# Moving the second token tile's projection ahead of the feed-forward loop, and giving the last tile's down projection other banks

### What does this kernel compute?

```python
x = L0_attn_x                                   # (8, 2048, 1024) float32
# attention block: LN, qkv, 16 heads of 64, causal, relative bias, projection, residual, LN
qkv = _layernorm(x) @ W_w.T + W_b
w = softmax(where(causal, -inf, q @ k.T / sqrt(1024)) + bias)
y = _layernorm(x) + (w @ v) @ proj_w.T + proj_b
x1 = x + _layernorm(_layernorm(y) * ln_g + ln_b)
# feed-forward block: ternary weights, 8-bit rows, INNER = 4096
def _bitlinear(x, w): return einsum('bsi,oi->bso', _act_quant(x), _weight_quant(w))
g = silu(_bitlinear(_layernorm(x1), w_gate)) * _bitlinear(_layernorm(x1), w_up)
out = x1 + _layernorm(_bitlinear(g, w_down))
```

### Which lines change?

Tile 0's rows and the projection's bias are loaded one head pair earlier, and tile 0's chain waits for these two alone, the other two constants only before the first norm. Three weight units move ahead of that chain. The projection of tile 1 moves from the first iteration into the last head pair, behind its group 26 of 40, and the first half of tile 1's chain (through its first layer norm) runs on VectorE between tile 0's rounding and the loop; its residual, scale and rounding stand earlier among the first iteration's products. The last tile's down accumulates in `ps_last`, which shares banks with nothing that tile 14's down uses and waits for the last gate and up instead; the last two transposes of `gq` and the loads of down weights are issued before the store of tile 14. The last tile is read out, added (on VectorE) and stored in two halves.

```diff
 SLOT, BEFORE, TURN = block_slots()
 MEAN_AT = (60, 116, 170)
 FIRST_PROJ = PER_PAIR * (NP - 1) + 6
-FIRST_CHAIN = 186
+FIRST_CHAIN = 189
 UP_AT = PER_PAIR * (NP - 1) + 6
+SECOND_PROJ = PER_PAIR * (NP - 1) + 26
...
             ps_u = [psum(m, f"ps_u{i}", [128, 512]) for i in range(2)]
             ps_dn = psum(m, "ps_dn", [128, D])
             ps_pj = [psum(m, f"ps_pj{i}", [128, 512]) for i in range(2)]
+        with ExitStack() as m:
+
+            ps_gu = psum(m, "ps_gu", [128, D])
+            ps_last = psum(m, "ps_last", [128, D])
 
         NSMALL = len(SMALL)
...
             for t in range(1, NT + 1):
                 transpose_gu(t - 1, 0)
                 transpose_gu(t - 1, 1)
+                transpose_gu(t - 1, 2)
+                if t == NT:
+                    transpose_gu(t - 1, 3)
+                    for i in range(4):
+                        load_down(8 * (t - 1) + i + 4)
+                    store_out(t - 2)
+                    break
                 if t >= 2:
                     store_out(t - 2)
-                transpose_gu(t - 1, 2)
                 for i in range(8):
                     if 8 * (t - 1) + i + 4 < 8 * NT:
                         load_down(8 * (t - 1) + i + 4)
...
                         load_x(t + 2)
                     if i == 5 and t + 1 < NT:
                         transpose_xq(t + 1)
-            store_out(NT - 1)
-            E.wait_ge(s_out, 16 * NT)
+            for h in range(2):
+                E.wait_ge(v_fin, h + 1)
+                E.dma_start(out=out[(NT - 1) * 128:NT * 128, h * 512:(h + 1) * 512], in_=ob[:, h * 512:(h + 1) * 512]
+                            ).then_inc(s_out, 16)
+            E.wait_ge(s_out, 16 * (NT + 1))
 
 
         def gpsimd_program(E):
...
                         rstd(0, mv2, rs2, v_mv2, p_rs2)
                     if 4 * hp + qd == 4 * NP - 1:
                         rstd(0, mv3, rs3, v_mv3, p_rs3)
+                        rstd(1, mv1, rs1, v_mv1, p_rs1)
                     normalize(4 * hp + qd)
                     if qd == 1 and hp >= 1 and hp + 1 < NP:
                         mask_bias(hp + 1)
...
                 if hp + 3 < NP:
                     E.wait_ge(t_sm, small_done(hp + 1, 3))
                     load_qk(hp + 3)
+                if hp == NP - 3:
+
+                    E.wait_ge(t_pv, PER_PAIR * (NP - 2))
+                    E.dma_start(out=xr[:], in_=x_in[0:128, :]).then_inc(l_first, 16)
+                    E.dma_start(out=pb_bc[:], in_=AP(projb_row.tensor, 0, [[0, 128], [1, D]])).then_inc(l_first, 16)
                 if hp == NP - 2:
 
                     E.wait_ge(t_sm, NSMALL)
-                    E.wait_ge(t_pv, PER_PAIR * (NP - 1))
-                    E.dma_start(out=xr[:], in_=x_in[0:128, :]).then_inc(l_first, 16)
-                    E.dma_start(out=pb_bc[:], in_=AP(projb_row.tensor, 0, [[0, 128], [1, D]])).then_inc(l_bc, 16)
                     E.dma_start(out=g_bc[:], in_=AP(lng_row.tensor, 0, [[0, 128], [1, D]])).then_inc(l_bc, 16)
                     E.dma_start(out=b_bc[:], in_=AP(lnb_row.tensor, 0, [[0, 128], [1, D]])).then_inc(l_bc, 16)
...
 
             def add_bias(t):
                 if t < NT:
-                    E.wait_ge(a_xpb, t)
+                    E.wait_ge(a_xpb, t - 1)
                     E.tensor_tensor(yb[:], yb[:], pb_bc[:], OP.add).then_inc(p_xpb, 1)
 
-            add_bias(1)
             for t in range(NT + 2):
                 if t >= 2:
                     rstd_out(t - 2)
+                if 2 <= t <= NT:
                     add_residual(t - 2)
                 if t + 1 < NT:
-                    rstd(t + 1, mv1, rs1, v_mv1, p_rs1)
+                    if t >= 1:
+                        rstd(t + 1, mv1, rs1, v_mv1, p_rs1)
                     rstd(t + 1, mv2, rs2, v_mv2, p_rs2)
                     rstd(t + 1, mv3, rs3, v_mv3, p_rs3)
                     add_bias(t + 2)
...
                         E.wait_ge(a_sm, NSMALL)
                         project(0, 0)
                         project(0, 1)
+                    if gg - LAG == SECOND_PROJ:
+                        project(1, 0)
+                        project(1, 1)
 
 
             def gate_up(t, k):
...
                 pi = 8 * t + i
                 E.wait_ge(l_wd[pi % 4], 16 * (pi // 4 + 1))
                 E.wait_ge(l_gt[i // 2], 16 * (t + 1))
-                if i == 0 and t:
+                to = ps_last if t == NT - 1 else ps_dn
+                if i == 0 and t == NT - 1:
+                    E.wait_ge(a_silu, 8 * NT)
+                    E.wait_ge(v_prod, 8 * NT)
+                elif i == 0 and t:
                     E.wait_ge(a_o, t)
                 for kc in range(4 * i, 4 * i + 4):
                     for fh in range(2):
-                        mm = E.matmul(ps_dn[:, fh * 512:(fh + 1) * 512], gq_fm[:, kc, :],
+                        mm = E.matmul(to[:, fh * 512:(fh + 1) * 512], gq_fm[:, kc, :],
                                       wd_sb[:, pi % 4, kc - 4 * i, fh * 512:(fh + 1) * 512],
                                       start=(kc == 0), stop=(kc == 31))
                 mm.then_inc(t_wd, 1)
...
                 for k in range(8):
                     if t < NT:
                         gate_up(t, k)
-                    if k < 2 and t + 1 < NT:
-                        if t == 0 and k == 0:
+                    if k < 2 and t >= 1 and t + 1 < NT:
+                        if t == 1 and k == 0:
                             E.wait_ge(p_o, 4 * NP)
                         project(t + 1, k)
                     if t == 1 and k == 1:
...
                 keep_values(t)
 
 
+            def norm_of_x(t):
+                own.inc(E.tensor_scalar(yb[:], xr[:], rsx[:, t:t + 1], nbx[:, t:t + 1], OP.mult, OP.add))
+                own.wait(E)
+                own.inc(E.tensor_tensor(yb[:], yb[:], pb_bc[:], OP.add))
+                own.wait(E)
+
             def add_proj(t, fh):
                 cols = slice(fh * 512, (fh + 1) * 512)
                 E.wait_ge(t_pj, 2 * t + fh + 1)
-                if t and fh == 0:
-                    E.wait_ge(p_xpb, t)
+                if t >= 2 and fh == 0:
+                    E.wait_ge(p_xpb, t - 1)
                 E.tensor_tensor(yb[:, cols], ps_pj[fh][:], yb[:, cols], OP.add).then_inc(v_y, 1)
 
             def row_stats(of, mv, done):
...
                 E.wait_ge(t_wd, 8 * t + 8)
                 if t:
                     E.wait_ge(p_rso, t)
-                row_stats(ps_dn, mvo, v_mvo)
+                row_stats(ps_last if t == NT - 1 else ps_dn, mvo, v_mvo)
 
 
             for u in range(U_EARLY, FIRST_CHAIN):
                 weight_unit(u)
-            E.wait_ge(l_first, 16)
-            E.wait_ge(l_bc, 48)
-            own.inc(E.tensor_scalar(yb[:], xr[:], rsx[:, 0:1], nbx[:, 0:1], OP.mult, OP.add))
-            own.wait(E)
-            own.inc(E.tensor_tensor(yb[:], yb[:], pb_bc[:], OP.add))
-            own.wait(E)
+            E.wait_ge(l_first, 32)
+            E.wait_ge(t_pv, PER_PAIR * (NP - 1))
+            norm_of_x(0)
             add_proj(0, 0)
             add_proj(0, 1)
             stats_y(0)
             weight_unit(FIRST_CHAIN)
+            E.wait_ge(l_bc, 32)
             norm_y(0)
             weight_unit(FIRST_CHAIN + 1)
             residual(0)
...
             own.inc(E.tensor_scalar(yb[:], yb[:], sx[:, 0:1], MAGIC, OP.mult, OP.add))
             own.wait(E)
             E.tensor_scalar(xq_tm[:], yb[:], MAGIC, None, OP.subtract).then_inc(v_xq, 1)
-            for u in range(FIRST_CHAIN + 3, NU):
-                weight_unit(u)
+
+            E.wait_ge(v_xq, 1)
+            E.wait_ge(l_xr, 16)
+            norm_of_x(1)
+            add_proj(1, 0)
+            add_proj(1, 1)
+            stats_y(1)
+            norm_y(1)
 
             for t in range(NT + 2):
                 nxt = t + 1 < NT
...
                     product(t, 0)
                 if t >= 2:
                     stats_out(t - 2)
-                if nxt:
+                if t == NT + 1:
+                    for h in range(2):
+                        cols = slice(h * 512, (h + 1) * 512)
+                        E.wait_ge(a_o, NT + h)
+                        E.tensor_tensor(ob[:, cols], ob[:, cols], x1(NT - 1)[:, cols], OP.add).then_inc(v_fin, 1)
+                later = t >= 1 and nxt
+                if later:
                     add_proj(t + 1, 0)
+                if t == 0:
+                    residual(1)
                 if t < NT:
                     product(t, 1)
                     largest(t, 0)
+                if t == 0:
+                    scale_x1(1)
                 if 1 <= t <= NT:
                     round_gu(t - 1, 2)
                 if t < NT:
                     product(t, 2)
-                if nxt:
+                if later:
                     add_proj(t + 1, 1)
                     stats_y(t + 1)
                 if 1 <= t <= NT:
...
                 if t < NT:
                     product(t, 3)
                     largest(t, 1)
```

(23 more changed lines are left out.)

### What does the profiler show before the change?

How to read it: one execution, slowest core, us unless ns; L and a number is a source line. 1 busy time by engine, 2 the same in 40 slices (tenths; PEclk the granted TensorE clock), 3 DMA queues, 4 the chain that set the end, 5 groups by cost and what they waited for, 6 DMA issues and landing times.

```text
span 1309.6 us, 24080 instructions; the slowest of 8 cores (1303.0 to 1309.6 us)
## 1 busy us (share of the span) xinstructions
PE 1230.8 (94%) x8070; PEld 498.6 (38%) x8070; DVE 799.3 (61%) x1120; ACT 603.9 (46%) x775; POOL 246.2 (19%) x388
## 2 busy tenths in 40 slices
PE   1999999999999999989999999999999999999975
PEld 0443333333333332233444444444444444444431
DVE  3565557699776774665467556656755775566430
ACT  1363878888787887822312322333133123223320
POOL 4331010111102111301212211220222122112102
PEclk9999999999999999998999999999999999999997
DMA  9999999976888878423575656557455655655453
GB/s 200 273 299 191 299 288 339 284 243 209 225 256 228 242 253 276 139 81 73 137 170 127 152 155 150 133 140 172 137 141 137 171 133 146 155 149 133 131 151 113
DMA packets 202824, 243.15 MB, mean 186 GB/s; under 512 B 92480, under 2 KB 166336, under 8 KB 202704
## 3 DMA queue, kind: packets, MB, share of 16 engines
q1 hardware_dynamic: 196128, 222.41, 60.4%
q0 software_dynamic: 5520, 14.99, 6.5%
q10 hardware_dynamic: 1056, 4.19, 1.0%
HBM read 212.38 MB, written 16.91 MB: 175 GB/s over the span
## 4 chain that ended last, share of the span: by engine, by line
PE 86%; DMA 6%; DVE 3%; ACT 2%; issue 2%; POOL 1%; SPq 0%; POOLq 0%; DVEq 0%; ACTq 0%
PE ps_g L679 16%; PE ps_u L682 16%; PE ps_dn L694 16%; PE ps_sm L582 8%; PE ps_s L615 8%; PE ps_o L638 7%; DMA x_sb<-x 6%; PE ps_den L641 4%; PE ps_s L620 4%; PE ps_pj L650 4%; PE ps_v L566 2%; ACT gu_i L1085 0%; DMA wd_sb<-wd_q 0%; ACT p_sb L1031 0%; DVE xn_bf L734 0%
## 5 line engine op out<-in xcount | busy, mean ns | idle before, releaser
L1031 ACT ACTIVATE p_sb<-ps_s 128x1024 bf16<-128x1024 f32 (+1 forms) x320 | 279.9, 901 | 50.1 <-PE ps_s L620 39.7
L679 PE MATMUL ps_g<-wg_sb,xq_fm 128*128 128x512 fp8e4 x1024 | 243.5, 381 | 10.0 <-DMA xq_fm<-xq_tm 7.8
L694 PE MATMUL ps_dn<-wd_sb,gq_fm 128*128 128x512 fp8e4 x1024 | 238.5, 382 | 13.9 <-ACT ob L1091 12.3
L682 PE MATMUL ps_u<-wu_sb,xq_fm 128*128 128x512 fp8e4 x1024 | 242.7, 380 | 0.0
L1079 ACT ACTIVATE g_act<-ps_g,rsg 128x512 bf16<-128x512 f32 x128 | 86.8, 681 | 296.2 <-PE ps_u L682 295.9
L875 DVE TENSOR_TENSOR gu<-g_act,ps_u 128x512 f32<-128x512 bf16 x128 | 87.5, 684 | 218.8 <-ACT g_act L1079 218.3
L694 PEld LDWEIGHTS ps_dn<-wd_sb,gq_fm 128*128 128x128 bf16 x1024 | 100.1, 98 | 137.8 <-issue 19.8
L679 PEld LDWEIGHTS ps_g<-wg_sb,xq_fm 128*128 128x128 bf16 x1024 | 99.5, 98 | 134.0 <-issue 17.3
L682 PEld LDWEIGHTS ps_u<-wu_sb,xq_fm 128*128 128x128 bf16 x1024 | 100.3, 98 | 121.9 <-issue 1.6
L615 PE MATMUL ps_s<-oT,k_sb 64*64 64x512 bf16 (+3 forms) x1280 | 121.8, 369 | 5.1 <-ACT p_sb L1031 2.1
L638 PE MATMUL ps_o<-p_sb,v_sb 128*64 128x512 bf16 (+3 forms) x640 | 120.5, 373 | 4.0 <-ACT osb L1038 3.8
(11 more groups left out here) (117 smaller groups left out, 1165.7 us busy)
## 6 DMA issues: line engine op xcount, KB each, us to landing
wd_sb<-wd_q SPq DMA_DIRECT2D x128, 512.0 KB, 4.4
chunk<-wuT SPq DMA_DIRECT2D x44, 512.0 KB, 6.1
chunk<-wdT SPq DMA_DIRECT2D x40, 512.0 KB, 5.5
chunk<-wgT SPq DMA_DIRECT2D x32, 512.0 KB, 11.1
chunk_more<-wdT SPq DMA_DIRECT2D x24, 512.0 KB, 18.3
chunk_more<-wuT SPq DMA_DIRECT2D x20, 512.0 KB, 23.7
x_sb<-x SPq DMA_DIRECT2D x16, 512.0 KB, 13.4
chunk_q<-wgT SPq DMA_DIRECT2D x16, 512.0 KB, 16.1
```

Source lines behind the costliest of these rows:

```text
L679: E.matmul(ps_g[k % 2][:], xq_fm[:, t % 2, kc, :], wg_sb[:, kc, k * 512:(k + 1) * 512], start=(kc == 0), stop=(kc == 7))
L682: mm = E.matmul(ps_u[k % 2][:], xq_fm[:, t % 2, kc, :], wu_sb[:, kc, k * 512:(k + 1) * 512], start=(kc == 0), stop=(kc == 7))
L694: mm = E.matmul(ps_dn[:, fh * 512:(fh + 1) * 512], gq_fm[:, kc, :], wd_sb[:, pi % 4, kc - 4 * i, fh * 512:(fh + 1) * 512], start=(kc == 0) ...
L1031: E.activation(p_sb[:, gg % 3, :, 0:n], ps_s[gg % 2][:, :, 0:n], AF.Exp, scale=1.0).then_inc(a_exp, 1)
```

### What were the times without the change?

| | |
|---|---|
| Time, three executions | 1309.17 us median (1307.14 to 1391.11) |
| Profiled execution | 1311.11 us; span of its slowest core 1309.6 us, all cores 1303.0 to 1309.6 us |
| Busy: TensorE, VectorE, ScalarE, GpSimd | 1230.8 (94%), 799.3 (61%), 603.9 (46%), 246.2 us (19%) |
| TensorE on the chain that ended last | 86% of the span |
| Mean granted TensorE clock, slowest core | 0.986 of full speed |
| First gate matmul of the loop; last matmuls of the last down end | 551.76 us; 1297.24 us |
| Tile 0's chain: projection added, `xq_fm` transfer issued | 519.13 us, 545.23 us |
| Tile 1's chain: first half of the projection added, `xq_fm` transfer issued | 558.15 us, 589.12 us |
| Eight matmuls of 128x512 in the loop | 1.73 us |
| Waits for down weights within the last down | 0.92 and 0.64 us |
| Half a row, tensor with tensor, on VectorE; half a row activated on ScalarE | 0.68 us each |

### What did the forecast say?

TensorE was taken to bound both places, with idle time in each. About 11.5 us at the front (7.4 + 1.8 + 2.4) and 7 at the end (3.9 + 1.6 + 1.6), together 18.5, gave 1290.5 us, range 1284 to 1298.

### What happened to the run time?

New time over old: 0.9881, so faster.

The changed kernel takes 0.9881 of the time before (95% interval 0.9857 to 0.9905): 15.6 us off 1309.8 us, or about 1294 us. In the profiled execution (1295.05 us) the slowest core's span is 1293.4 us.

What follows compares the result with a forecast made beforehand.

Steps and rivals of the forecast that it cites:

- the chain's lead: Loop's front: with tile 1's chain started earlier, its integers are transposed near 577 us, removing TensorE's 7.4 us wait.
- the projection's place: Loop's front: two projections (3.5 us) move into the last head pair; TensorE pays them all the same.
- The slow restart: Loop's front, after the pause: 16 matmuls on a lower clock take 5.9 us, usually 3.45; 2.4 us gained.
- the waits of the gates: Loop's front: two earlier gates wait 1.8 us for tile 0's products; counted as gained.
- the earlier start of the last down: Kernel's end: not waiting for ScalarE to free the accumulator, the last down starts 3.9 us earlier.
- waits for weights: Kernel's end: two waits, 1.6 us, go because the loads no longer queue behind the previous store.
- the halves: Kernel's end: scaling and addition, 3.7 us, take about 2.1 in halves with additions on VectorE; 1.6 us gained.
- The way to a slower kernel: Before the loop: late tile 1 rows or statistics delay its start some 10 us, about 1318 us; slower 0.03.

### Why was the prediction right, and which of its terms were off?

**The main cause.** The change took time out in two places where TensorE had no other work. At the loop's front it removed a wait of 7.4 us for tile 1's transposed integers and 2.4 us of slow restart behind it, since tile 1's chain now starts ahead of the loop. At the end it let the last down projection start 3.7 us earlier, in banks that need no read-out first, and shortened the way from the last read-out to the end by 2.6 us, in halves. The two parts add up. The kernel with the change at the loop's front alone took 1299.8 us, 9.4 us less than before; the kernel with the change at the end alone took 1301.01 us, 8.1 us less; both together took 15.6 us less, with an interval of 12.4 to 18.7. The forecast was 18.5 us by the same two parts, 11.5 at the front and 7 at the end.

**The front: the chain's lead, not the projection's place.** The prediction said that TensorE idled 7.4 us before tile 1 because that tile's norms and rounding ran between tile 0's products on VectorE, and that starting this chain ahead of the loop would have its integers transposed six microseconds early. That is what happened: the transpose is issued at 575.11 us and lands 3.1 us later, tile 1's gate starts at 585.09 without a gap, and the idle time of 7.4 to 7.5 us that every core had is gone. With the projection left early and only the chain put back among the products, the pause was back at 7.48 us and the time at 1302.88 us, no better than with the change at the end alone. The projection's 3.45 us are paid in either place, as forecast.

**The slow restart.** The prediction counted 2.4 us for the matmuls after the pause. Before the change the granted clock from 592.5 to 598.4 us, behind 7.4 us of idleness, is 0.57 of full on average, a mix of 1.2 and 2.4 GHz: the first eight matmuls take 3.57 us and the third eight 1.89. In the changed kernel it stays 1.00 from 571 to 592 us, and the 16 matmuls take 3.46 us and not 5.9. The Trainium skill's page "TensorE: Matmul & The Clock Gate", Part 1, says that the throttled state is the default and activity releases it. The trace agrees, here and at the end, where the granted clock is 0.51 for the first 4.3 us after a pause of 6.5 us, and was 0.51 as well after the pause of 10.4 us before the change.

**The term that failed: the waits of the gates.** The prediction counted 1.8 us for two gates that waited on tile 0's products and said they would go. They did not: on all eight cores the gates of the changed kernel wait 2.2 us, 1.32 in tile 0 and 0.85 in tile 1. The scaling of tile 1 (567.24 to 570.45 us on VectorE) now stands ahead of tile 0's third product, and the fifth gate waits 1.32 us for that product: this wait moved with the chain, and with only the projection moved it was 1.8 us as before. The second wait is new. Tile 1 now follows tile 0 without a pause, while ScalarE still has the rounding of tile 0's output (589.49 to 593.76 us) ahead of tile 1's first SiLU (594.80), so the first product of tile 1 is late for its third gate. 7.4 + 2.4 - 0.4 gives the 9.4 us that the loop is shorter net, where 11.5 were forecast.

**The end: the sum right, its shares less so.** Forecast were 3.9 us from the earlier start of the last down, 1.6 from waits for weights, and 1.6 from the halves, about 7 in all. The medians of the eight cores show 3.7, some 0.4 and 2.6, and the whole end shorter by 7.3 (41.2 to 33.9 us). That the sum came out is in part luck: one term was 1.2 us too large and another 1.0 too small. With the last down back in the old banks TensorE paused 9.9 us again and the end took 37.5 us; with the output in one piece it took 36.4. The waits for weights stayed, 0.9 to 2.0 us on each core: on the slowest core the last load goes into a buffer that comes free only when the down's fourth piece is done, is issued right then (1274.9 us) and lands 6.9 us later, with three pieces of 1.73 us left to cover it. Before the change the last load was issued when the fourth piece was done, too (1288.5 us), so the store behind which the loads no longer queue was not what held this one. No run put that order of loads and store back alone. The halves gave more than forecast because the last store also lands sooner: it is issued 2.3 us after the read-out's start where it was 3.8, and lands 2.1 us later where it took 2.7. The Trainium skill's page "DMA: Bandwidth & Descriptors", section "Anatomy of one DMA — SWDGE (gpsimd) path", gives a transfer on GpSimd's path a fixed cost of about 2 us beside a part that goes by its bytes. The trace of these stores, issued by SyncE, agrees in kind: half the bytes save 0.6 us of 2.7.

**The way to a slower kernel.** The prediction named GpSimd: holding the last pair's normalization behind tile 1's statistics would delay the first SiLU and the whole loop. It did not come up, since the statistics were done at 552.0 us, GpSimd had tile 1's scale ready at 553.1 and began the normalization at 557.75, when its inputs came from ScalarE (557.60).

**The early rows.** With the first rows and the bias loaded a pair later, and tile 0's chain waiting for all four loads, the kernel took 0.9884 of the time before, as the changed kernel did (0.9881). The early rows bought slack: without them tile 0's integers came 5.6 us ahead of the loop on the slowest core and not 10.2, and TensorE waited some 2.6 us more there in the first tile, but on five cores nothing was lost.

### What carries over to other kernels?

When an engine waits at a loop's second iteration and no later one, the dependent chain lacks a lead: start the chain ahead of the loop, and look at the products that it will then stand in front of. Moving the bounding engine's own work out of that iteration gained nothing by itself here: the work was paid ahead of the loop instead. At the end of a kernel, give the last accumulation banks that no one is still reading, and expect the waits behind that one to be what remains (here 6.7 us for the last tile's activations, and 1.2 for weights in a ring of four buffers).

### What was not expected of the hardware?

Tiny operations on GpSimd took two to three times as long while VectorE made a pass over a weight block. GpSimd's timeline in the changed kernel:

```profile
525.66 0.22 POOL L486 TENSOR_SCALAR rs<-mv 128x1 f32<-128x1 f32 x1
526.03 0.57 POOL L488 TENSOR_TENSOR rs<-rs,neghalf 128x1 f32<-128x1 f32 x1
531.23 0.64 POOL L486 TENSOR_SCALAR rs<-mv 128x1 f32<-128x1 f32 x1 [4.64 <-DVE mv L856]
532.01 1.40 POOL L488 TENSOR_TENSOR rs<-rs,neghalf 128x1 f32<-128x1 f32 x1
...
565.59 0.22 POOL L486 TENSOR_SCALAR rs<-mv 128x1 f32<-128x1 f32 x1 [5.67 <-DVE mv L856]
565.96 0.57 POOL L488 TENSOR_TENSOR rs<-rs,neghalf 128x1 f32<-128x1 f32 x1
```

and VectorE's over the second pair:

```profile
531.03 0.75 DVE L797 TENSOR_SCALAR c<-chunk,nth 128x1024 bf16<-128x1024 f32 x1
531.70 1.28 DVE L812 SCALAR_TENSOR_TENSOR stage<-chunk,th,c 128x1024 fp8e4<-128x1024 f32 x1
```

At 525.66 us VectorE is idle (it waits for this very result), and the two operations take 0.22 and 0.57 us. At 531.23 it works on a block, and they take 0.64 and 1.40, ending at 531.87 and 533.41, shortly behind VectorE's two passes (531.78 and 532.98). It is not any work of VectorE that does this: at 565.59 VectorE multiplies an operand in `ps_u` (565.34 to 566.00) and then reduces (566.11 to 567.33), and they take 0.22 and 0.57 again. The Trainium skill's page "SBUF — State Buffer", section "SBUF: two separate sides", says that the two engines lock a shared port pair against each other for a whole instruction, when VectorE's operation has two inputs in SBUF or runs in a two-port mode. The rows agree with that; no run here was made to isolate it. The cost is on the chain: by these rows (0.42 + 0.83 us) a weight unit put between the chain's steps to fill VectorE's wait lengthens that wait by an estimated 1.25 us.

A second surprise is how long loads on GpSimd's queue take to land. With the rows late, four loads of 512 KB issued between 506.33 and 507.97 us landed on the slowest core 6.7, 9.2, 13.2 and 15.5 us after their issue, so 2.8 to 4.5 us apart; in the kernel before, the fourth took 10.2 us. The last three repeat one row of 1024 values on 128 partitions and the first does not, so the repeated row is not shown to be the cause, which stays open.
